# The last expert of two feed-forward layers in single tiles, with one bias added by TensorE

### What is the reference?

```python
x = x + 0.5 * ffn(layernorm(x), ...)          # FFN 1
x = x + attn(layernorm(x), ...)               # 16 heads, causal, D_HEAD 64
x = x + 0.5 * ffn(layernorm(x), ...)          # FFN 2, same weights as FFN 1

def ffn(x):                                   # x: 4 x 512 x 128, E = 8 experts, DFF = 512
    x_attn = layernorm(x) @ attn_w + attn_b + x
    g = x_attn.reshape(2, E, 128, 128)        # two tiles of 128 tokens per expert
    h = gelu(g @ w1[e] + b1[e])
    y = h @ w2[e] + b2[e]
    return gelu(y @ next_w + next_b)
```

### Which lines change?

The last expert of each FFN is no longer taken with both tiles at once from `output` on: `output_tile` makes 128 columns at a time, each into a bank of its own, and ScalarE copies each by itself. Expert 6's next product stands between the two half outputs in FFN 2, and ahead of both in FFN 1. The first tile's `next_b` is still added by VectorE; the second tile's comes from a product of the identity with the row of `next_b`, over which the product with `next_w` is accumulated, and the gelu reads the bank. In FFN 2 the residual and the transfer to memory are made per tile as well. In FFN 1 the projection of q for the second pair moves from behind the last output to right behind that of k.

```diff
             def next_tiles(f):        # TensorE, new
+                pe.wait_ge(y_ready, outputs(f, e))
+                pe.matmul(LAST_O[0], yT[:, k, i * P:(i + 1) * P], wnext[:], start=True, stop=True).then_inc(next_full, 1)
+                if f == 0:
+                    pe.wait_ge(kq_ready, 2)
+                pe.matmul(LAST_O[1], ident[:], nb_row[:, 0, :], start=True, stop=False)
+                pe.wait_ge(y_ready, outputs(f, e, 1))
+                pe.matmul(LAST_O[1], yT[:, k + 2, i * P:(i + 1) * P], wnext[:], start=False, stop=True
+                          ).then_inc(next_full, 1)
...
+            def output_tile(f, m):    # TensorE, new
+                pe.wait_ge(y_ready, outputs(f, e - 2 + m))
+                for c in range(FC):
+                    pe.wait_ge(h_ready, (f * E + e) * FC + c + 1)
+                    ins = pe.matmul(Y_BANK[1 - m][:, 0:P], w2_sb[:, e % NW, c, :], hT[:, par, c, cols],
+                                    start=(c == 0), stop=(c == FC - 1))
+                ins.then_inc(y_full, 1)
...
                         project_qk(0, 1, 1, banks[4])
+                        pe.wait_ge(o_biased, E - 2)
+                        project_qk(0, 1, 0, banks[3])
                         pe.wait_ge(h_ready, (E - 1) * FC + 2)
                         next_dense(f, e - 1)
...
-                    if f + e > 0:
+                    if e == E - 1:
+                        output_tile(f, 0)
+                        if f == 1:
+                            next_dense(f, E - 2)
+                        output_tile(f, 1)
+                    elif f + e > 0:
                         output(f, e)
...
                 experts(f, 1)
-                if f == 0:
-                    pe.wait_ge(o_biased, E - 2)
-                    project_qk(0, 1, 0, banks[3])
-                else:
-                    next_dense(f, E - 2)
-                next_dense(f, E - 1)
+                next_tiles(f)
...
+                def output_tile(m):   # ScalarE, new
+                    act.wait_ge(y_full, outputs(f, E - 1, m))
+                    act.activation(yT[:, k + 2 * m, i * P:(i + 1) * P], Y_BANK[1 - m][:, 0:P],
+                                   ACT.Identity, bias=consts[:, C_B2 + E - 1:C_B2 + E]).then_inc(y_ready, 1)
+                def finish_tiles():
+                    o_last = o_sb[(E - 1) % 2]
+                    act.wait_ge(o_biased, f * E + E)
+                    act.activation(o_last[:, 0, :], o_last[:, 0, :], ACT.Gelu).then_inc(o_ready, 1)
+                    act.wait_ge(next_full, outputs(f, E - 1, 1))
+                    act.wait_ge(resid_done, resids(f, E - 3))
+                    act.activation(o_last[:, 1, :], LAST_O[1], ACT.Gelu).then_inc(o_ready, 1)
...
                             qk_high(3, k_hi, 1, C_BK + 1, banks[4])
+                            qk_high(4, q_hi, 1, C_BQ + 1, banks[3])
                             finish(E - 2)
...
-                        if f + e > 0:
+                        if e == E - 1:
+                            output_tile(0)
+                            if f == 1:
+                                finish(E - 2)
+                            output_tile(1)
+                        elif f + e > 0:
                             output(e)
...
             qk_low(3, k_lo, k_hi, 1, C_BK + 1, banks[4])      # VectorE, FFN 1
-            next_bias(0, 7)
             qk_low(4, q_lo, q_hi, 1, C_BQ + 1, banks[3])
+            next_bias_tile(0)
...
-            next_bias(1, E - 1)                               # VectorE, FFN 2
-            residual(1, E - 1)
+            next_bias(1, E - 2)
+            next_bias_tile(1)
+            residual(1, E - 2)
+            for m in range(MB):
+                residual_tile(m)
...
+            for m in range(MB):                               # the queue of transfers
+                sp.wait_ge(resid_done, resids(1, E - 1) + m)
+                sp.dma_start(tile_of(out_dram, E - 1, m), tile_of(x_res, E - 1, m)).then_inc(out_done, 16)
```

More of the change, by code:

```diff
@@ L287, in macaron_kernel @@
         O_BANK = [banks[4], banks[3], banks[0], banks[7]]
+        LAST_O = [banks[7][:, 0:P], banks[6][:, 0:P]]
         x_dram = resid.rearrange("b (t p) d -> p (b t) d", p=P)
@@ L312, in resids, with outputs, tile_of @@
             return f * (E - 2) + e + 1
+        def outputs(f, e, m=0):
+            return f * (E + 1) + e + 1 + m
+        def tile_of(x, e, m):
+            k, i = e // TB, e % TB
+            return x[:, (k + 2 * m) * TB + i, :]
         def o_view(e):
@@ L353, in load_expert @@
                 if f * E + e >= NW:
-                    sp.wait_ge(y_full, f * E + e - NW + 1)
+                    sp.wait_ge(y_full, outputs(f, e - NW) if e >= NW else outputs(0, e - NW + E, 1 if e == NW - 1 else 0))
                 sp.dma_start(w1_sb[:, e % NW, :], w1[e]).then_inc(expert_in[e % NW], 16)
@@ L381, in _ @@
                 load_expert(1, e)
-            for e in range(E):
+            for e in range(E - 1):
                 sp.wait_ge(resid_done, resids(1, e))
                 sp.dma_start(expert_tiles(out_dram, e), expert_tiles(x_res, e)).then_inc(out_done, 16)
-            sp.wait_ge(out_done, 16 * E)
+            for m in range(MB):
+                sp.wait_ge(resid_done, resids(1, E - 1) + m)
+                sp.dma_start(tile_of(out_dram, E - 1, m), tile_of(x_res, E - 1, m)).then_inc(out_done, 16)
+            sp.wait_ge(out_done, 16 * (E + 1))
         @block.gpsimd
@@ L435, in _ @@
             for e in (E - 2, E - 1):
-                pool.wait_ge(o_ready, e + 1)
+                pool.wait_ge(o_ready, outputs(0, e, 1 if e == E - 1 else 0))
                 tiles = expert_tiles(x_res, e)
@@ L524, in output @@
                     k, i = e // TB, e % TB
-                    act.wait_ge(y_full, f * E + e + 1)
+                    act.wait_ge(y_full, outputs(f, e))
                     act.activation(yT[:, k:k + 3:2, i * P:(i + 1) * P],
@@ L534, in finish @@
                     act.activation(o_sb[e % 2], o_sb[e % 2], ACT.Gelu).then_inc(o_ready, 1)
+                def output_tile(m):
+                    k, i = 1, TB - 1
+                    act.wait_ge(y_full, outputs(f, E - 1, m))
[8 more added lines that the diff above has]
+                    act.activation(o_last[:, 1, :], LAST_O[1], ACT.Gelu).then_inc(o_ready, 1)
                 def first_expert():
@@ L583, in ffn @@
                 experts(1)
-                if f == 0:
-                    qk_high(4, q_hi, 1, C_BQ + 1, banks[3])
-                else:
-                    finish(E - 2)
-                finish(E - 1)
+                finish_tiles()
                 if f == 0:
@@ L809, in next_bias @@
                 n = f * E + e
-                dve.wait_ge(next_full, n + 1)
+                dve.wait_ge(next_full, outputs(f, e))
                 if e >= 2:
@@ L816, in residual, with next_bias_tile, residual_tile @@
             def residual(f, e):
-                dve.wait_ge(o_ready, f * E + e + 1)
+                dve.wait_ge(o_ready, outputs(f, e))
                 tiles = expert_tiles(x_res, e)
                 dve.scalar_tensor_tensor(tiles, o_sb[e % 2], 0.5, tiles, ALU.mult, ALU.add).then_inc(resid_done, 1)
+            def next_bias_tile(f):
+                dve.wait_ge(next_full, outputs(f, E - 1))
+                dve.wait_ge(resid_done, resids(f, E - 3))
+                dve.tensor_tensor(o_sb[(E - 1) % 2][:, 0, :], LAST_O[0], nb_row[:, 0, :], ALU.add).then_inc(o_biased, 1)
+            def residual_tile(m):
+                dve.wait_ge(o_ready, outputs(1, E - 1, m))
+                tile_out = tile_of(x_res, E - 1, m)
+                dve.scalar_tensor_tensor(tile_out, o_sb[(E - 1) % 2][:, m, :], 0.5, tile_out, ALU.mult, ALU.add
+                                         ).then_inc(resid_done, 1)
             def x_affine(b, bank):
@@ L1003, in _ @@
             residual(1, 3)
-            for e in range(TB, E - 1):
+            for e in range(TB, E - 2):
                 next_bias(1, e)
                 residual(1, e)
-            next_bias(1, E - 1)
-            residual(1, E - 1)
+            next_bias(1, E - 2)
[3 more added lines that the diff above has]
+                residual_tile(m)
         @block.tensor
@@ L1046, in second_dense @@
                 for j in range(2):
-                    pe.wait_ge(y_ready, f * E + TB - 1 + j)
+                    pe.wait_ge(y_ready, outputs(f, TB - 2 + j))
                     front_transpose(f, 1, 0, j)
@@ L1109, in output @@
                 if e % TB >= 2:
-                    pe.wait_ge(y_ready, f * E + e - 1)
+                    pe.wait_ge(y_ready, outputs(f, e - 2))
                 for c in range(FC):
@@ L1121, in next_dense @@
                     pe.wait_ge(wnext_in, 16)
+                    pe.wait_ge(nb_in, 16)
                 if n == E + 1:
@@ L1125, in next_dense @@
                     pe.wait_ge(xin_ready, 1)
-                pe.wait_ge(y_ready, n + 1)
+                pe.wait_ge(y_ready, outputs(f, e))
```

(13 more changed lines are left out.)

### What did one profiled run look like?

The page is one execution under the profiler, slowest core; times in us unless marked ns, Lnnn a source line. Parts: engine busy times, 40 slices in busy tenths (PEclk is TensorE's granted clock), DMA queues, the critical chain, the costliest instruction groups (busy, mean ns, idle before and its releaser), DMA issues.

```text
span 407.2 us, 8256 instructions
## 1 busy us (share of the span) xinstructions
PE 396.5 (97%) x2811; PEld 304.3 (75%) x2811; DVE 302.3 (74%) x1026; ACT 295.0 (72%) x823; POOL 265.4 (65%) x352
## 2 busy tenths in 40 slices
PE   7999989999999999999999999999999999999995
PEld 6888866777777877667777777777777776779885
DVE  6869498989988479998784887888659998454322
ACT  3555699887788577888883889887768889824463
POOL 5365168998999848989874889888835865511000
PEclk9999999999999999999999999999999999999999
DMA  6992000000000000000000000000051000001511
GB/s 201 267 273 64 2 1 2 2 1 2 0 2 2 0 2 2 0 2 2 1 2 0 2 2 1 2 2 0 3 159 49 2 0 2 2 0 54 163 49 47
DMA packets 23155, 13.93 MB, mean 34 GB/s; under 512 B 7053, under 2 KB 20938, under 8 KB 23114
## 3 DMA queue, kind: packets, MB, share of 16 engines
q1 hardware_dynamic: 22960, 13.34, 12.4%
q10 hardware_dynamic: 154, 0.07, 0.1%
HBM read 12.35 MB, written 1.05 MB: 33 GB/s over the span
## 4 chain that ended last, share of the span: by engine, by line
PE 82%; DVE 10%; POOL 4%; ACT 3%; issue 1%; POOLq 0%; DVEq 0%; ACTq 0%
PE bank L1247 15%; PE bank L1231 14%; PE bank L1218 14%; PE bank L1113 6%; PE bank L1102 6%; PE bank L1015 6%; PE bank L1016 4%; PE bank L1017 4%; PE bank L1265 4%; DVE prob L900 2%; ACT prob L618 2%; POOL prob L449 2%; PE bank L1256 2%; PE bank L1128 1%; PE bank L1088 1%; PE bank L1035 1%
## 5 line engine op out<-in xcount | busy, mean ns | idle before, releaser
L449 POOL TENSOR_TENSOR prob<-prob,row_rec 128x384 f32<-128x384 f32 (+3 forms) x256 | 176.4, 722 | 58.1 <-DVE row_rec L907 58.0
L618 ACT ACTIVATE prob<-prob,neg_max 128x128 f32<-128x128 f32 (+3 forms) x256 | 140.2, 549 | 30.0 <-DVE neg_max L900 30.0
L900 DVE CUSTOM_DVE_ANT_0 prob<-bank,mask 128x128 f32<-128x128 f32 (+3 forms) x256 | 109.4, 483 | 25.0 <-PE bank L1218 24.2
L1231 PE MATMUL bank<-ident,prob 128*128 128x128 f32 x640 | 85.8, 273 | 1.4 <-ACT probT L628 0.9
L1231 PEld LDWEIGHTS bank<-ident,prob 128*128 128x128 f32 x640 | 74.8, 141 | 14.6 <-ACT probT L628 1.5
L1247 PE MATMUL bank<-probT,v_sb 128*64 128x256 f32 (+3 forms) x512 | 76.0, 439 | 0.0
L916 DVE COPY probT<-bank 128x512 f32<-128x512 f32 (+1 forms) x96 | 56.2, 595 | 23.1 <-PE bank L1231 20.9
L1247 PEld LDWEIGHTS bank<-probT,v_sb 128*64 128x64 f32 x512 | 33.9, 136 | 42.8 <-issue 38.2
L628 ACT COPY probT<-bank 128x512 f32<-128x512 f32 (+1 forms) x96 | 48.4, 511 | 13.5 <-PE bank L1231 11.4
L618 ACT ACTIVATION_READ_ACCUMULATOR prob<-prob,neg_max 128x1 f32 x256 | 47.9, 187 | 0.0
L1218 PE MATMUL bank<-k_hi,q_lo 64*128 64x128 f32 (+3 forms) x256 | 44.9, 345 | 1.3 <-DVE q_lo L830 1.3
(11 more groups left out here) (110 smaller groups left out, 635.3 us busy)
## 6 DMA issues: line engine op xcount, KB each, us to landing
w_sb<-in_L_ffn_w SPq DMA_DIRECT2D x32, 256.0 KB, 5.1
out_x<-x_res SPq DMA_DIRECT2D x8, 128.0 KB, 1.8
x_res<-in_L_attn_resid_stream SPq DMA_DIRECT2D x2, 256.0 KB, 4.5
probT<-in_L_attn_W_q SPq DMA_DIRECT2D x1, 512.0 KB, 7.0
probT<-in_L_attn_W_k SPq DMA_DIRECT2D x1, 512.0 KB, 9.8
probT<-in_L_attn_W_v SPq DMA_DIRECT2D x1, 512.0 KB, 8.7
wo<-in_L_attn_W_o SPq DMA_DIRECT2D x1, 512.0 KB, 8.0
bv_row<-in_L_attn_b_v SPq DMA_DIRECT2D x1, 512.0 KB, 7.2
```

The costliest lines, as they stand in the source:

```text
L449: pool.tensor_tensor(chunk, chunk, row_rec[:, p % 2, s:s + 1].broadcast_to([P, P * (qi + 1)]), ALU.mult).then_inc(prob_ready, 1)
L618: act.activation(chunk, chunk, ACT.Exp, bias=neg_max[:, p % 2, s:s + 1], scale=-1.0, accum_out=row_sum[:, p % 2, s:s + 1]).then_inc(exp_do ...
L900: dve.tensor_tensor_reduce(prob[:, p % 2, h, Q_AT[qi]:Q_AT[qi] + w], src, mask[:, S - w:S], -SCALE, BIG, ALU.add, ALU.min, neg_max[:, p % ...
L1231: ins = pe.transpose(bank[:, at + (qi - key) * P:at + (qi - key + 1) * P], prob[:, p % 2, h, Q_AT[qi] + key * P:Q_AT[qi] + (key + 1) * P], ...
```

### What were the times without the change?

| | us |
|---|---|
| median of three runs | 408.65 |
| the profiled execution: time, span | 409.04, 407.2 |
| TensorE (PE) busy, share of the span | 396.5, 97% |
| ScalarE (ACT) busy | 295.0, 72% |
| VectorE (DVE) busy | 302.3, 74% |
| copy of y with its bias, 128x256 (ScalarE) | 0.47 |
| last gelu, 128x256 (ScalarE) | 0.42 |
| next_b added, 128x256 (VectorE) | 0.42 |
| residual, 128x256 (VectorE) | 0.43 |

### Faster or slower?

The edit hardly moved the run time (-0.25%).

| | before | after |
|---|---|---|
| time, median us | 409.02 | 407.91 |
| ratio of the times, 95% interval | | 0.9975 (0.9965 to 0.9985) |
| the profiled execution: time, span | 409.04, 407.2 | 407.47, 405.7 |

The change made the kernel 0.25% faster, about 1.0 us of 409 (0.6 to 1.4 by the interval). Of the 22 executions after, one took 411.33 us and the others 407.39 to 408.51.

What follows compares the result with a forecast made beforehand. TensorE was taken to limit FFN 2 near its end, then a tail of single operations; ScalarE alone the exponentials behind FFN 1. Sum: 408.65 - 0.8 (FFN 2) - 0.45 (FFN 1) = 407.4 us, range 406.8 to 408.2.

Steps and rivals of the forecast that it cites:

- The tail of FFN 2 has nothing to hide behind, so what leaves it leaves the time: End of FFN 2: single operations run on after TensorE's work; last residual estimated at 404.0 instead of 405.0.
- The queue of three transfers takes part of that, and 0.8 us is left: End of FFN 2: three transfers at 0.37 us each queue up; last issued near 404.2 instead of 405.0, 0.8 us gained.
- The bias from TensorE takes a VectorE pass off the path: FFN 2, last expert's second tile: TensorE adds the bias (about 0.22 us more there), and one VectorE pass (0.43) leaves the path.
- The half outputs (expert 7's output one tile at a time) with expert 6's product between them bring expert 6 out sooner: FFN 2: expert 6's next product comes 1.7 us earlier minus one half output (0.87); its gelu ends near 402.4.
- VectorE held the last bias sum back before: End of FFN 2 before: the last bias sum starts only at 403.67, because VectorE takes it behind expert 6's residual.
- FFN 1 gives 0.5 us at the table load and 0.45 at the end: FFN 1: last gelu, leading into the table load, ends at 51.3, 0.5 us earlier; 0.45 of it reaches the end.
- ScalarE alone sets the pace from there on: Behind FFN 1's table load: ScalarE alone limits the exponentials, TensorE's attention steps follow without slack, so 0.45 us reaches the end.
- The pause that q fills is gained: FFN 1: TensorE's work grows by 0.2 us, but the pause before expert 6's product goes; no separate size given.
- VectorE's list with both low halves ahead of the first tile's bias in FFN 1 holds the table load back: FFN 1: table load held back by 1 us while the queue eats the tail's gain gives 409.6 us; slower had chance 0.03.

### Why was the prediction right, and which terms were off?

Forecast were 407.4 us, within 406.8 to 408.2, and faster. Measured were 407.91 us against 409.02, a ratio of 0.9975 (0.9965 to 0.9985): about 1.0 us gained where 1.25 was forecast, from a median of 408.65. The main cause of the gain is the shorter tail of FFN 2. With FFN 1 put back as it was and FFN 2 alone changed, the kernel took 407.81 us against 408.97, a ratio of 0.9971 (0.9959 to 0.9983), all of the measured gain.

The traces, counted from the first product of expert 6's output in FFN 1, show a gain of 1.21 us. That this is so near to 1.25 is in part luck: the tail of FFN 2 gave more than forecast (0.92 for 0.8) and FFN 1 less (0.26 for 0.45).

- **The tail of FFN 2 has nothing to hide behind, so what leaves it leaves the time: right.** Forecast was a last residual 1.0 us earlier; in the trace it came 0.97 us earlier, counted from the first product of expert 6's output in FFN 2 (5.71 us and 6.68).
- **The queue of three transfers takes part of that, and 0.8 us is left: right in direction, made up otherwise.** Counted from the same product, the last issue came 0.74 us earlier and the span's end 0.92 (8.01 us and 8.93). The last issue waits 0.25 us in the queue; the one ahead of it took 0.47 us, not the 0.37 of the forecast. A term that the forecast left out gives the other 0.18: from the last issue to the end it takes 2.05 us with 64 KB and took 2.23 with 128 KB. With expert 7's result put into one transfer of 128 KB, the last issue came 0.22 us sooner still, and the end just 0.06.
- **The bias from TensorE takes a VectorE pass off the path: right for the engines, worth little at the end.** With VectorE adding that bias too, the last residual came 0.43 us later, but the end of the span moved from 8.01 to 8.10 us after expert 6's first product. Most of what the engines save there is waited for in the queue.
- **The half outputs (expert 7's output one tile at a time) with expert 6's product between them bring expert 6 out sooner: right, and at the end they count through the queue.** With expert 7's output whole again and expert 6's product behind it, the last residual came just 0.15 us later, yet the span ended 0.42 later: expert 6's transfer was issued 0.42 us later, and the other two follow it through the queue.
- **VectorE held the last bias sum back before: right, and less than half of it.** In the kernel before, with only that order exchanged, the last residual came 0.42 us earlier and the end 0.40. With the 0.42 of the half outputs and the 0.09 of TensorE's bias that makes 0.91 of the 0.92; each is one trace against its own neighbour, so that they simply add up is not shown.
- **FFN 1 gives 0.5 us at the table load and 0.45 at the end: mis-sized.** The table load came 0.40 us earlier, and 0.26 of it was left at the transposes in attention that wait for ScalarE's copies. The exponentials behind the table load kept the 0.40: they end 14.39 us after expert 6's output and not 14.79. The step that failed is that ScalarE alone sets the pace from there on: the copies of the next k and q stand behind the exponentials, and they took longer. On the chain before:

```profile
59.44 0.58 ACT k_hi L602
60.02 0.57 ACT q_hi L602
```

And after:

```profile
58.68 0.61 ACT k_hi L634
59.29 0.68 ACT q_hi L634
```

That gives 0.14 us back. The products that these copies read gained only 0.13 us against expert 6's output. TensorE starts its first score products 0.2 us later than before (6.37 us and 6.16), since it has the bias product and the wait for the second tile's copy ahead of them, and VectorE's first maximum starts 0.21 later (7.51 and 7.30). Before, VectorE then waited 0.24 us for ScalarE's first sums; after, it has no such wait, and the products of the next k and q wait for VectorE's maxima. Before:

```profile
55.10 0.18 DVE L907 RECIPROCAL row_rec<-row_sum 128x4 f32<-128x4 f32 x1 [0.24 <-ACT prob L618]
...
58.10 0.50 PE L1015 MATMUL bank<-xT_hi,wproj_lo 128*128 128x512 f32 x1 [0.80 <-DVE neg_max L900]
...
59.35 0.39 PE L1017 MATMUL bank<-xT_hi,wproj_hi 128*128 128x512 f32 x1
...
59.91 0.67 ACT L602 ACTIVATE q_hi<-bank,consts 128x512 fp32r<-128x512 f32 x1
```

After:

```profile
57.61 0.50 PE L1063 MATMUL bank<-xT_hi,wproj_lo 128*128 128x512 f32 x1 [1.04 <-DVE neg_max L945]
...
58.61 0.69 ACT L634 ACTIVATE k_hi<-bank,consts 128x512 fp32r<-128x512 f32 x1
...
58.86 0.39 PE L1065 MATMUL bank<-xT_hi,wproj_hi 128*128 128x512 f32 x1
...
59.28 0.69 ACT L634 ACTIVATE q_hi<-bank,consts 128x512 fp32r<-128x512 f32 x1
```

TensorE's last q product ends at 59.25 and the copy starts at 59.28. Before, that product ended at 59.74 and ScalarE came to it only at 59.91.

- **The pause that q fills is gained: wrong.** With q in FFN 1 projected behind the half outputs again, the table load came at 6.81 us after expert 6's output and attention's transposes at 18.73, against 6.77 and 18.81. The pause ahead of expert 6's product only moves to the last product, which then waits 0.20 us for ScalarE's copy.
- **VectorE's list with both low halves ahead of the first tile's bias in FFN 1 holds the table load back, the way to slower that was named: it did not.** The bias sum waited for TensorE's product (0.27 us in the timeline), not for the low halves of k and q.

That FFN 1's 0.26 us is also in the measured time can't be shown: the full change and FFN 2 alone (0.9975 and 0.9971) can't be told apart, and the difference would be 0.06%. It is seen in traces alone: in those of the five kernels with the changed FFN 1, one of them with q in its old place (18.73 to 18.85 us), and in those of the three with the old one (19.06 to 19.07), counted from expert 6's output to attention's transposes. From there to FFN 2 all eight take 334.56 to 334.64 us.

### What carries over to other kernels?

At the end of a kernel, follow the chain to the last landing and not to the last arithmetic: when the last results leave in several transfers from one queue, the result before the last can decide when the last is issued. So bring the second-last result out early, count each issue (0.34 to 0.47 us here) as an operation on the path, and count the size of the last transfer (0.18 us here between 64 and 128 KB). When an operation moves into a pause, look for where the pause goes; here TensorE met it again at its next handover.

### What did the runs show of the hardware?

- Half the width was far from half the time on ScalarE: the copy of y with its bias took 0.37 us at 128 columns and 0.47 at 256. The Trainium skill, "ScalarE: Activation LUTs", section "What ACT_TABLE_LOAD costs", gives about 280 ns plus 0.833 ns per column for an operation with such a bias per partition, by an estimate 0.39 and 0.49; the trace agrees within 0.02 us. On VectorE the bias sum took 0.29 and 0.42. Only on TensorE was half the width half the time (eight products in 0.89 and 1.73 on the chain).
- An issue on the transfer queue took 0.37 us for 128 KB (the median); for 64 KB it took 0.45 to 0.47 where it followed another at once, and 0.34 where the queue had been empty. The Trainium skill, "DMA: Bandwidth & Descriptors", section "Rules for kernel authors", says to coalesce many small transfers into one large one. Here one transfer of 128 KB for two of 64 KB ended 0.06 us sooner, which agrees, but only just.
- The same opening differs from run to run by more than this change's smaller half is worth: the first product of expert 6's output in FFN 1 starts between 44.00 and 44.92 us in the eight traces. Two profiles are therefore compared from a common mark on, and not by their spans.
